# The last batch computed densely by all experts in both expert stages, the dispatched experts first

### Which function is being tuned?

```python
x = x + attn_a(layernorm(x))      # local, then global attention; x is (8, 512, 128)
x = x + ffn(layernorm(x))         # the expert layer below
x = x + attn_b(layernorm(x))      # a Mamba layer: convolution, gate, state scan
x = x + ffn(layernorm(x))         # the same expert layer again

def ffn(inputs, Wr, br, W1, b1, W2, b2):     # E = 8 experts, D = 128, N = 4096 tokens
    x = inputs.reshape(N, D); C = N // E      # C = 512
    probs = softmax(x @ Wr + br)
    gate = max(probs); idx = argmax(probs); mask = one_hot(idx)
    pos = cumsum(mask, axis=0) * mask         # the place of a token among those of its expert
    mask = mask * (pos < C)                   # full experts drop the tokens that come later
    combine = gate * mask ... one_hot(pos)    # (N, E, C)
    expert_in = einsum('nd,nec->ecd', x, combine)
    h = relu(einsum('ecd,edf->ecf', expert_in, W1) + b1)
    eo = einsum('ecf,efd->ecd', h, W2) + b2
    return einsum('ecd,nec->nd', eo, combine)
```

### Which lines change?

The last batch (LAST = 7) is no longer scattered. In each expert stage a work list puts the 8 dispatched experts first and then 8 dense ones: every expert's two products are done on all 512 rows of the last batch, and VectorE adds each, weighted by a 128x1 column of gates (zero where the token went elsewhere or the expert was full), to x1. The router of the last batch is threaded between the first dispatched experts. The slots are loaded once seven batches are scattered and the last probabilities-times-values product is done; the router of batch 6 moves forward by some steps; the transposes of Mamba's weights move into the attention stage's last slot; the last batch's gather and its output scatters fall away, and its output is stored by one plain DMA at the end. Buffers are laid out anew.

```diff
+LAST = B - 1
+ROUTED, DENSE = 0, 1
+WORK = ([(ROUTED, e) for e in range(E)] + [(DENSE, e) for e in range(E)],
+        [(ROUTED, e) for e in range(E)] + [(DENSE, e) for e in range(E)])
+SCATTERED = (16 * T * (LAST - LAST // 2), 16 * T * (LAST // 2))
 NT = B * T
...
-                todo += [[(3, "tt", c - 1)], [(0, "dd", c - 1)], [(3, "xt", c - 1)], [(0, "lg", c - 1), (3, "ps", c - 1)]][g]
+                if c < LAST:
+                    todo += [[(3, "tt", c - 1)], [(0, "dd", c - 1)], [(3, "xt", c - 1)], [(0, "lg", c - 1), (3, "ps", c - 1)]][g]
+                else:
+                    todo += [[(3, "tt", c - 1)], [(0, "dd", c - 1)], [(1, "xt", c - 1), (3, "lg", c - 1)], [(0, "ps", c - 1)]][g]
...
-                sp.wait_ge(K[f"n_scat{p}"], 16 * NT // 2)
+                sp.wait_ge(K[f"n_scat{p}"], SCATTERED[p])
+            sp.wait_ge(K["pv"], T * NU)
             for e in range(E):
                 sp.dma_start(n_xe[e], slot_a[e * CAP:(e + 1) * CAP].rearrange("(t p) d -> p t d", p=P)).then_inc(K[f"n_in{e}"], 16)
...
                 sp.wait_ge(K["n_ye"], e + 1)
                 sp.dma_start(slot_y[e * CAP:(e + 1) * CAP].rearrange("(t p) d -> p t d", p=P), n_ye[e % EQ]).then_inc(K[f"n_kept{e % EQ}"], 16)
-            for c in range(B):
+                if e == 0:
+                    sp.wait_ge(K["m_free"], filled("dd", LAST))
+                    sp.dma_start(d_b2, a["ffn_b2"]).then_inc(K["n_w"], 16)
+            for c in range(LAST):
 
                 sp.wait_ge(K["m_x"], c + 1 + FREE)
                 sp.dma_start(out[c].rearrange("(t p) d -> p t d", p=P), x1[:, T + c * T:T + (c + 1) * T]).then_inc(K["o_fill"], 16)
             for p in range(2):
-                sp.wait_ge(K[f"o_scat{p}"], 16 * NT // 2)
+                sp.wait_ge(K[f"o_scat{p}"], SCATTERED[p])
+            for n_, count in (("m_silu", 4 * B), ("m_zg", 4 * B), ("m_z", 4 * B), ("m_Yd", B - 1), ("m_Y", B - 1), ("m_y", B - 1)):
+                sp.wait_ge(K[n_], count)
             for e in range(E):
                 sp.dma_start(o_xe[e], slot_b[e * CAP:(e + 1) * CAP].rearrange("(t p) d -> p t d", p=P)).then_inc(K[f"n_in{e}"], 16)
+            sp.wait_ge(K["n_ye"], len(WORK[0]) + WORK[1].index((DENSE, E - 1)) + 1)
+            sp.dma_start(out[LAST].rearrange("(t p) d -> p t d", p=P), x1[:, T + LAST * T:T + B * T]).then_inc(K["o_fill"], 16)
             sp.wait_ge(K["o_fill"], 16 * B)
             for q in range(EQ):
...
+                if c >= 1 and g == (3 if c < LAST else 2):
                     ffn_prefix(c - 1)
             ffn_rows(B - 2)
...
-            ffn_prefix(B - 1)
-            ffn_rows(B - 1)
+            ffn_prefix(LAST)
...
-            for s in range(B + 2):
+            for s in range(B + 1):
...
-                if once(s + 1):
+                if s + 1 < LAST:
                     fetch(s + 1, (T - 1,))
...
-                if once(s + 2):
+                if s + 2 < LAST:
                     fetch(s + 2, range(T - 1))
...
-            pool.wait_ge(K["o_fill"], 16 * B)
+            pool.wait_ge(K["o_fill"], 16 * LAST)
             for e in range(E):
                 q = e % EQ
-                pool.wait_ge(K["n_ye"], E + e + 1)
+                pool.wait_ge(K["n_ye"], len(WORK[0]) + WORK[1].index((ROUTED, e)) + 1)
                 for t in range(T):
                     nc.gpsimd.indirect_dma_start(
                         out=out.rearrange("b s d -> (b s) d"), out_offset=bass.IndirectOffsetOnAxis(ap=n_back[q][:, t:t + 1], axis=0),
                         in_=n_ye[q][:, t], in_offset=None, bounds_check=B * S - 1, oob_is_err=False,
                     ).then_inc(K[f"o_out{q}"], 16)
+                if e == 0:
+                    ffn2_prefix(LAST)
...
+            def gated_rows(f):
+
+                if f == 0:
+                    act.wait_ge(K["n_gate"], B)
+                    act.wait_ge(K["n_scat1"], SCATTERED[1])
+                else:
+                    act.wait_ge(K["o_gate"], B)
+                    act.wait_ge(K["o_scat1"], SCATTERED[1])
+                for t in range(T):
+                    last = nc.scalar.activation((n_xg, o_xg)[f][1][:, t, 0:D], n_xn[:, t], ACT.Copy, scale=n_gate[:, t:t + 1])
+                last.then_inc(K["n_routed" if f == 0 else "o_routed"], 1)
+
+            def dense_in(f):
+
+                act.wait_ge(K["d_pe"], 3 * f + 1)
+                nc.scalar.activation(d_xT, ps[:, 6, :], ACT.Copy).then_inc(K["d_act"], 1)
+                act.wait_ge(K["d_pe"], 3 * f + 2)
+                nc.scalar.activation(d_sT, ps[0:E, 7, :], ACT.Copy).then_inc(K["d_act"], 1)
+
             def experts_n(f):
-                for e in range(E):
-                    p, k = e % 2, E * f + e
-                    act.wait_ge(K["n_xe_T"], k + 1)
-                    if k >= 2:
-                        act.wait_ge(K["n_h"], k - 1)
-                    nc.scalar.activation(n_xeT[p], ps[:, p, :], ACT.Copy).then_inc(K["n_xeTs"], 1)
+                for i, (kind, e) in enumerate(WORK[f]):
+                    p, r, k = e % 2, E * f + e, len(WORK[0]) * f + i
+                    if kind == ROUTED:
+                        act.wait_ge(K["n_xe_T"], r + 1)
+                        if r >= 2:
+                            act.wait_ge(K["n_h"], place(r - 2) + 1)
+                        nc.scalar.activation(n_xeT[p], ps[:, p, :], ACT.Copy).then_inc(K["n_xeTs"], 1)
                     act.wait_ge(K["n_h"], k + 1)
                     if k >= 2:
                         act.wait_ge(K["n_y"], k - 1)
-                    nc.scalar.activation(n_hT[p], ps[:, 2 + p, :], ACT.Relu, bias=n_b1[:, e:e + 1]).then_inc(K["n_hT"], 1)
+                    nc.scalar.activation(n_hT[k % 2], ps[:, 2 + k % 2, :], ACT.Relu, bias=n_b1[:, e:e + 1]).then_inc(K["n_hT"], 1)
+                    if f == 0:
+                        if i == 2:
+                            evac_xt(LAST)
+                        if i == 5:
+                            router_exp(LAST)
+                        if i == 6:
+                            gated_rows(0)
+                        if i == 7:
+                            dense_in(0)
+                    else:
+                        if i == 1:
+                            ffn2_norm(LAST)
+                        if i == 3:
+                            ffn2_evac(LAST)
+                        if i == 4:
+                            ffn2_exp(LAST)
+                            gated_rows(1)
+                            dense_in(1)
 
...
-                    if g == 3 and c >= 1 and k == 1:
+                    if 1 <= c < LAST and g == 3 and k == 1:
                         router_shift(c - 1)
-                    if g == 3 and c >= 1 and k == 2:
+                    if 1 <= c < LAST and g == 3 and k == 2:
                         router_pick(c - 1)
+                    if c == LAST and g == 2 and k == 3:
+                        router_shift(c - 1)
+                        router_pick(c - 1)
+                    if c == LAST and g == 3 and k == 1:
+                        router_gate(c - 1)
                     if g == 0 and c >= 2 and k == 0:
                         router_gate(c - 2)
             for u in range(-LAG, NU):
                 slot(u)
-            router_gate(B - 2)
...
-            dve.wait_ge(K["l_rs"], PR + 1)
-
-            dve.wait_ge(K["m_full"], filled("xt", B - 2))
-            dve.wait_ge(K["n_routed"], B - 1)
-            for t in range(T):
-                last = nc.vector.tensor_scalar(n_xn[:, t], own[t], n_mv[:, t, 0:1], n_rs[:, t:t + 1], ALU.subtract, ALU.mult)
-                if t < T - 1:
-                    ch(last)
-            last.then_inc(K["n_xn"], 1)
-            router_shift(B - 1)
-            router_pick(B - 1)
-            router_gate(B - 1)
-            dve.wait_ge(K["m_free"], M_ALL)
...
             setup_mamba()
+            dve.wait_ge(K["l_rs"], PR + 1)
+
+            dve.wait_ge(K["m_full"], filled("xt", B - 2))
+            dve.wait_ge(K["n_routed"], B - 1)
+            for t in range(T):
+                last = nc.vector.tensor_scalar(n_xn[:, t], own[t], n_mv[:, t, 0:1], n_rs[:, t:t + 1], ALU.subtract, ALU.mult)
+                if t < T - 1:
+                    ch(last)
+            last.then_inc(K["n_xn"], 1)
             dve.wait_ge(K["m_w"], 16 * N_MAMBA)
...
+            def gate_of_experts():
+
+                do(nc.vector.scalar_tensor_tensor(d_gk, n_at, float(CAP), n_gate, ALU.is_lt, ALU.mult))
+                nc.vector.tensor_tensor(d_s, n_one, per_expert(d_gk), ALU.mult).then_inc(K["d_dve"], 1)
+
+            def dense_bias(f):
+
+                dve.wait_ge(K["d_pe"], 3 * f + 3)
+                xl = x1[:, T + LAST * T:T + B * T, :]
+                do(nc.vector.tensor_tensor(xl, ps[:, 6, :].rearrange("p (t d) -> p t d", t=T), xl, ALU.add))
+
+            def dense_output(f, i, e):
+
+                k = len(WORK[0]) * f + i
+                dve.wait_ge(K["n_y"], k + 1)
+                for t in range(T):
```

(179 more changed lines are left out.)

31 lines of the change are left out of this document (10 added, 21 removed).

### What did one profiled run look like?

One profiled execution on the slowest core, in us unless ns is written; L12 is line 12 of the kernel. 1 busy time (PEld: TensorE's weight loads), 2 busy tenths in 40 slices (PEclk: granted clock), 3 DMA queues, 4 the chain that ended last, 5 costly groups with the idle time before them and its releaser, 6 DMA issues. The chain is left out here.

```text
span 1078.9 us, 15024 instructions
## 1 busy us (share of the span) xinstructions
PE 781.4 (72%) x4755; PEld 426.8 (40%) x4757; DVE 770.2 (71%) x1629; ACT 558.6 (52%) x1200; POOL 547.8 (51%) x860
## 2 busy tenths in 40 slices
PE   3865558769998888898998964457877778775260
PEld 2464456212232322222222232325665566664140
DVE  4889995448998888888899621367888988773050
ACT  2501104227887878787888842225556565462130
POOL 5577777202253746455462632241667666443255
PEclk9976688678999999999999975768889998787585
DMA  7082000052222222222100003310111011000220
GB/s 182 1 165 71 4 0 0 12 129 31 32 37 36 42 39 37 40 34 34 32 3 2 3 0 79 88 18 2 21 37 29 13 22 21 11 11 11 89 78 10
DMA packets 60186, 40.64 MB, mean 38 GB/s; under 512 B 9967, under 2 KB 58439, under 8 KB 60113
## 3 DMA queue, kind: packets, MB, share of 16 engines
q1 hardware_dynamic: 43696, 29.12, 13.2%
q10 hardware_dynamic: 8224, 6.34, 2.7%
q0 software_dynamic: 8192, 4.29, 2.4%
HBM read 15.51 MB, written 18.97 MB: 32 GB/s over the span
## 5 line engine op out<-in xcount | busy, mean ns | idle before, releaser
L1443 DVE TENSOR_REDUCE arena<-ps 128x1 f32<-128x512 f32 x512 | 322.0, 684 | 58.5 <-PE ps L1961 55.5
L1116 ACT ACTIVATE arena<-ps 128x512 f32<-128x512 f32 x512 | 276.4, 595 | 58.8 <-PE ps L1972 55.2
L1961 PE MATMUL ps<-arena 48*128 48x512 bf16 x512 | 165.4, 395 | 8.4 <-DVE arena L1443 6.7
L1972 PE MATMUL ps<-arena 51*128 51x512 bf16 x512 | 155.5, 386 | 9.9 <-DMA arena<-arena 7.4
L1983 PE MATMUL ps<-arena 128*32 128x512 f32 x1024 | 137.2, 608 | 4.1 <-ACT arena L1087 3.2
L1972 PEld LDWEIGHTS ps<-arena 51*128 51x128 bf16 x512 | 31.6, 94 | 147.9 <-ACT arena L1116 118.2
L1675 DVE SCALAR_TENSOR_TENSOR arena<-ps,arena 128x511 f32<-128x511 f32 (+2 forms) x96 | 71.3, 745 | 7.5 <-ACT arena L1203 5.3
L883 POOL DMA_INDIRECT x<-slot_y,arena x32 | 51.4, 1605 | 47.8 <-DMA slot_y<-arena 32.1
L1882 PE MATMUL ps<-arena,ident 128*128 128x128 f32 x512 | 62.4, 288 | 10.6 <-ACT arena L972 10.6
L1882 PEld LDWEIGHTS ps<-arena,ident 128*128 128x128 f32 x512 | 62.7, 205 | 14.2 <-DVE arena L462 11.1
L774 POOL TENSOR_TENSOR arena<-arena 128x8 bf16<-128x8 bf16 x48 | 9.6, 200 | 106.0 <-DVE arena L1496 103.3
(11 more groups left out here) (288 smaller groups left out, 1717.6 us busy)
## 6 DMA issues: line engine op xcount, KB each, us to landing
arena<-arena SPq DMA_DIRECT2D x168, 64.0 KB
slot_b<-zeros ACTq DMA_DIRECT2D x1, 4128.0 KB, 27.9
arena<-slot_b SPq DMA_DIRECT2D x8, 516.0 KB, 7.1
slot_a<-zeros ACTq DMA_DIRECT2D x1, 2064.0 KB, 14.8
arena<-slot_a SPq DMA_DIRECT2D x8, 258.0 KB, 5.6
arena<-in_attn_a_x SPq DMA_DIRECT2D x8, 256.0 KB, 4.2
slot_y<-arena SPq DMA_DIRECT2D x8, 256.0 KB, 2.3
out<-x SPq DMA_DIRECT2D x8, 256.0 KB, 2.4
```

The costliest lines, as they stand in the source:

```text
L1116: nc.scalar.activation(eb[q % 8][:], ps[:, ST + q % 3, :], ACT.Exp, scale=SCALE).then_inc(K["exp"], 1)
L1443: nc.vector.tensor_reduce(mx[u % 2][:, k, h:h + 1], ps[:, SS + s % 3, :], AX.X, ALU.max).then_inc(K["max"], 1)
L1961: nc.tensor.matmul(ps[:, SS + s % 3, :], qpk[c % R][lo:lo + PROD, hp, k * P:(k + 1) * P], kpk[c % R][lo:lo + PROD, hp, :], start=True, sto ...
L1972: nc.tensor.matmul(ps[:, ST + q % 3, :], kpk[c % R][lo:lo + KA, hp, k * P:(k + 1) * P], qpk[c % R][lo:lo + KA, hp, :], start=True, stop=Tr ...
```

### What were the times without the change?

| | before |
|---|---|
| median of 3 runs | 1081.08 us (1078.74 to 1084.15) |
| the profiled execution's own time | 1080.64 us |
| its span in the profile | 1078.9 us |
| TensorE matmul busy | 781.4 us (72%) |
| VectorE busy | 770.2 us (71%) |
| ScalarE busy | 558.6 us (52%) |
| GpSimd busy | 547.8 us (51%) |
| mean granted TensorE clock | 0.858 |
| output scatters of the second stage, L951, 32 of them | 31.6 us, 987 ns each |
| scatters into the slots, L809 and L856, 32 each | 32.3 us each |

### What happened to the run time?

Faster: a run takes 3.9% less time than it did.

| | before | after |
|---|---|---|
| median | 1080.41 us (4 runs, 1078.74 to 1084.15) | 1038.37 us (4 runs, 1033.40 to 1045.57) |
| profiled execution: own time, span | 1080.64 us, 1078.9 us | 1033.40 us, 1031.5 us |
| mean granted TensorE clock of it | 0.858 | 0.909 |
| GpSimd gathers from slot_y | 32 | 28 |

The ratio is 0.961, 95% interval 0.955 to 0.967: 42 us less, where 41 were forecast.

What follows compares the result with a forecast made beforehand. The prediction took one serial chain at each end of the Mamba stage as the bound. First stage 24.5 - 4 - 5 = about 15 us, second about 26: 1081.1 - 15 - 26 = 1040; predicted 1039 us, 1028 to 1052 in 8 of 10 cases.

Steps and rivals of the forecast that it cites:

- The experts start about 24.5 us earlier in the first stage: First expert stage: experts start from about 640 us instead of 664.53, as slots load under the last batch's projection.
- The router pieces and the dense start give back about 4 us there: First expert stage: router pieces and dense start, squeezed in between, take back about 4 us of the 24.5 gained.
- eight dense experts at 2.2 us, 17.4 in all, less VectorE's 12.2 us of idle time, cost a net 5 us in the first stage: Before Mamba: dense work holds VectorE back 17.4 us, less 12.2 it formerly idled for the gather; net cost 5 us.
- 27.4 us earlier scatters in the second stage: Second expert stage: experts start at about 993 us instead of 1020.42, 27.4 us earlier; GpSimd's 32 output scatters then bound the end.
- The scatters keep their length plus 1.5 us for the last batch's prefix: Second stage's end: 32 output scatters keep their length, plus about 1.5 us for the prefix behind the first expert.
- The dense experts hide beneath the scatters, just: Second stage: 17.4 us of dense work after the eighth dispatched expert hides under half the scatters, about 20 us.
- Mamba keeps its pace: Mamba stage between the expert stages: its steps should keep their pace; no gain or loss was counted.
- The rival of the forecast: Both expert stages: router chain stalls experts fully, no start gained, dense work added: about 1104 us; chance of slower 0.04.

### Why the time came out as forecast, and which term did not

The forecast was 1039 us and the time 1038.4. The mechanism was right, one term of the sum was not, and smaller ones were off the other way. That the total was met within 1 us is in part luck. In the traces the two stages gave 45.3 us where the forecast had 41, 5.6 more than forecast in the first and 1.3 less in the second. And the measured gain itself is not that sharp: it is 42 us by the medians and 47.4 by the two traced executions; and when variants were timed later, the kernel before had a median of 1087.0 us, and three variants of the changed kernel that moved or left out dense experts took 1038.6 to 1040.4, 47 to 48 less.

The main cause of the 42 us is that the last batch's own chain (norm, router, slot numbers, scatter, slot load) no longer stands in front of either expert stage. From the last attention residual to the first expert it was 26.3 us and is 0.7. From the last Mamba residual to the first output scatter it was 37.4 us and is 8.3. With the first stage alone put back to its old order, its length from the last attention residual to the first Mamba normalisation was 69.1 us again (68.5 before, 47.9 with the change), and the second stage kept its gain (58.7 us from the last Mamba residual to the end, against 85.1 before and 60.4 with the change). That kernel took 1055.8 us, where the kernel before, timed beside it, took 1087.0. So by these stretches the first stage contributes about 21 us and the second about 25.

- The experts start about 24.5 us earlier in the first stage: measured 25.6 by the distance to the last residual. Right.
- The router pieces and the dense start give back about 4 us there: measured 5.0, from the first expert to the first gather. Right in size, but it is a difference of two: from the first to the eighth dispatched result it was 21.9 us instead of 15.7, and up to the first result 5.9 instead of 7.5, as TensorE no longer begins at the lower clock.
- **The step that failed: eight dense experts at 2.2 us, 17.4 in all, less VectorE's 12.2 us of idle time, cost a net 5 us in the first stage.** They cost 1.3 us: with them left out it was 46.6 us from the last attention residual to the first Mamba normalisation, and 47.9 with them. The price was too high: a dense expert took 1.75 us, as its two products overlap on TensorE (1.12 and 1.05 us long, 0.96 apart), 14.0 in all. With that price the same sum gives 1.8, near the measured cost, but by luck, for the wait was wrong too: the forecast took VectorE's idle time for the room that was there, although VectorE wasn't what the Mamba stage waited for. GpSimd was. It issues seven gathers one behind the other and computes the first norm's root only then: 14.3 us from the first gather to the first normalisation, before and after. With the dense experts left out it was 14.3 us again (1040.4 us in all); with the root moved ahead of three of the gathers it fell to 12.5, in one execution. The 1.3 us lie ahead of the first gather, where TensorE does the first dense product before the eighth dispatched one. So the first stage gave 20.6 us in the traces, not 15.
- 27.4 us earlier scatters in the second stage: measured 29.1. Right in size; 1.5 of it is that from the first expert to the first scatter it took 9.3 us instead of 10.8.
- The scatters keep their length plus 1.5 us for the last batch's prefix (GpSimd's share of numbering its tokens by expert): it was 3.5. The prefix computes for 0.8 us, but GpSimd stands from the fourth scatter to the fifth for 4.2 us instead of 1.3: it waits 1.3 us for VectorE's choice of expert, and 1.1 us pass between the prefix and the next scatter. The end behind the last scatter grew by another 0.9. The second stage gave 24.7 us, not 26.
- The dense experts hide beneath the scatters, just: right, by 2.1 us. Left out of the second stage, they change nothing (60.4 us to the end with and without).
- Mamba keeps its pace: its common step is 33.1 us in every trace, but the whole stage took 287.1 us in the one trace before and 288.5 to 293.2 in the six traces with the change, 290.5 in the mean. A loss of some 3 us there is likely and, with one trace of the kernel before, not shown; it would bring the 45.3 us of the two stages down to the 42 of the medians. Its last step took 0.9 us longer in the changed kernel than before, mostly because one row of six products in it took 2.93 us instead of 1.56; why was not pursued.

The rival of the forecast, that in-order engines stall the experts for the router's full chain, did not happen in the first stage: the router's pieces spread over five experts cost 5.0 us, dense start included. In the second they do stall the experts (VectorE idle 6.75 us before the fifth result), but under the scatters.

A higher granted clock (0.909 against 0.858 over the whole execution) is mostly a companion of the change, but a small part of the gain came with it. While the old chain ran, from the last attention residual to the first expert, the granted clock was 0.50, the lower level of 1.2 GHz, and the first expert's four transposes then took 1.08 us where they take 0.60 later. The shorter ways to the first result (1.65 us in the first stage) and to the first scatter (1.45 in the second) bound what the clock gave at about 3 of the 45 us; part of it may be slots that had not yet landed. Once the queue of GpSimd sets the pace the clock does not matter: the last stretch took 60.4 us at 0.87 and at 0.75. In the 14.3 us ahead of Mamba it was 0.50 in the kernel before, where TensorE had nothing to do, and 0.94 with the change, where TensorE was busy with dense products for 8.1 us, and the stretch was equally long. The Trainium skill, page "TensorE: Matmul & The Clock Gate", section "Part 1: The HAM clock gate", says the gate follows how busy TensorE has recently been; the two rows agree.

The order that the change chose for the second stage, all dispatched experts in front, isn't where its time comes from. With three dense experts put between the last dispatched ones the kernel took 1038.6 us and the stage 61.0 instead of 60.4: results wait for scatters, and not the other way round.

### What carries over to other kernels?

When data-dependent dispatch needs the last batch's routing before any expert may start, computing that one batch densely can be cheaper than routing it, even at eight times the arithmetic, if another engine's serial queue already paces the stage. To price work put into idle time, take the distance from one piece of work to the next (1.75 us here) and not the sum of its overlapping busy times (2.17), and don't count the idle time of the engine that does it: find the engine that the next stage waits for and read in what order its queue issues. After such a change look at that queue again: here a 1.8 us root sat behind three gathers of the next batch. Moved ahead of them it shortened its stretch by 1.8 us in one execution; a gain in the total was not shown.

### What did the runs show of the hardware?

An indirect gather that adds into SBUF held GpSimd 1.55 to 1.70 us, and one followed another every 1.87 (2.00 after the first); an indirect scatter of rows of the same 512 bytes (128 elements of f32) mostly held it 0.97 us (up to 1.36), and one followed another every 1.28. The row of these issues paced the end of both stages: during the gathers the DMA engines were busy for 0.25 of the time, and leaving out the dense work changed neither stretch. The Trainium skill, page "DMA: Bandwidth & Descriptors", section "SWDGE vs HWDGE vs iDMA", sends what accumulates or is irregular to GpSimd; here both kinds run there. The two products of one expert (two records of 512 columns and eight of 128 in the trace), begun 0.96 us apart, shared TensorE so that an expert without transposes took 1.75 us, less than the 2.17 that their busy times add up to.
